# Depthwise convolution as folded products on TensorE, shorter normalisation chains, weight products placed earlier, and a last step in quarters

**Profile.** One profiled execution on the slowest core, in us unless ns is written; L12 is line 12 of the kernel. 1 busy time (PEld: TensorE's weight loads), 2 busy tenths in 40 slices (PEclk: granted clock), 3 DMA queues, 4 the chain that ended last, 5 costly groups with the idle time before them and its releaser, 6 DMA issues. The chain is left out here.

```text
span 161.5 us, 3732 instructions; the slowest of 8 cores (159.8 to 161.5 us)
## 1 busy us (share of the span) xinstructions
PE 147.8 (92%) x1518; PEld 103.6 (64%) x1519; DVE 129.9 (80%) x209; ACT 89.5 (55%) x213; POOL 64.0 (40%) x58
## 2 busy tenths in 40 slices
PE   7999998999999999989879787877999999999992
PEld 2488585688997799668557565553485566444491
DVE  0666699776745995898988869999969999999683
ACT  3154695042536074226078869999799489750020
POOL 7028800006256342402010000509439959699130
PEclk9999999999999999999999789998799999999999
DMA  5781000000000000000000000000000000000002
GB/s 123 196 182 6 4 0 0 6 0 6 4 4 0 4 4 4 0 4 0 0 0 4 0 0 0 4 0 4 0 0 0 2 0 0 0 4 0 0 0 65
DMA packets 5009, 2.55 MB, mean 16 GB/s; under 512 B 2112, under 2 KB 4736, under 8 KB 4992
## 3 DMA queue, kind: packets, MB, share of 16 engines
q1 hardware_dynamic: 4992, 2.31, 6.6%
HBM read 2.05 MB, written 0.26 MB: 14 GB/s over the span
## 5 line engine op out<-in xcount | busy, mean ns | idle before, releaser
L1013 POOL TENSOR_TENSOR arena<-arena,c_sb 128x1024 f32<-128x1024 f32 x15 | 35.1, 2367 | 28.3 <-DVE arena L1287 18.6
L1287 DVE TENSOR_TENSOR_SCAN arena<-arena,PS 128x1024 f32<-128x1024 f32 x16 | 36.0, 2276 | 1.8 <-PE PS L620 1.7
L660 PE MATMUL PS<-arena,tb 128*128 128x512 f32 x64 | 31.4, 622 | 1.0 <-POOL arena L1013 1.0
L476 PEld LDWEIGHTS PS<-work 64*64 64x64 f32 x832 | 27.4, 133 | 4.6 <-issue 3.9
L476 PE MATMUL PS<-work 64*64 64x72 f32 x832 | 29.4, 224 | 0.1
L992 POOL TENSOR_TENSOR work<-work 128x576 f32<-128x576 f32 (+1 forms) x12 | 14.6, 1229 | 33.4 <-DVE work L1127 30.2
L896 ACT ACTIVATE arena<-delta,negA 128x255 f32<-128x255 f32 x64 | 26.7, 502 | 0.0
L660 PEld LDWEIGHTS PS<-arena,tb 128*128 128x128 f32 x64 | 11.5, 197 | 11.4 <-issue 8.8
L740 ACT ACTIVATE work<-work 128x576 f32<-128x576 f32 (+1 forms) x12 | 7.2, 607 | 17.4 <-DVE work L1135 17.4
L627 PE MATMUL PS<-bcs,pick_s 128*128 128x256 bf16 x52 | 9.6, 279 | 3.3 <-ACT c_sb L740 2.0
L1271 DVE TENSOR_TENSOR PS<-PS,du 128x1024 f32<-128x1024 f32 x10 | 11.9, 1219 | 0.6 <-PE PS L627 0.5
(11 more groups left out here) (184 smaller groups left out, 242.8 us busy)
## 6 DMA issues: line engine op xcount, KB each, us to landing
df<-in_dft SPq DMA_DIRECT2D x1, 320.0 KB, 5.0
xin<-in_L_attn_a_x SPq DMA_DIRECT2D x1, 256.0 KB, 3.5
win<-in_L_attn_b_W_in SPq DMA_DIRECT2D x1, 256.0 KB, 4.4
convw_b<-in_L_attn_b_conv_w SPq DMA_DIRECT2D x1, 256.0 KB, 4.5
out_x<-x SPq DMA_DIRECT2D x2, 128.0 KB, 1.9
wqkv<-in_L_attn_a_W_attn SPq DMA_DIRECT2D x1, 192.0 KB, 5.2
tb<-in_tab SPq DMA_DIRECT2D x1, 154.0 KB, 3.2
wout<-in_L_attn_b_W_out SPq DMA_DIRECT2D x1, 128.0 KB, 4.6
```

What stands on the lines that cost most here:

```text
L476: mm = pe.matmul(pairs(b)[h, q, c0:ZC], lhs[b][h, q, 0:NL], rhs[b][h, q, c0:ZC], start=True, stop=True)
L660: mm = pe.matmul(bank(b, 0), ident, hc[b][:, k % 2, :, n, :], start=(k == 0 and n == 0), stop=(k == NU - 1 and n == NQ - 1))
L1013: pool.tensor_tensor(hc[b][:, k % 2].rearrange("p d n t -> p d (n t)"), hst[b][:, k % 2].rearrange("p d n t -> p d (n t)"), c_sb[b][:, k % ...
L1287: dve.tensor_tensor_scan(flat(hst[b][:, k % 2]), flat(dA[b][:, k % 2]), flat(driven(b)), 0.0, ALU.mult, ALU.add).then_inc(E["h_ready"][b], 1)
```

**Timings so far.**

| | us |
|---|---|
| median of 3 runs (163.12 to 163.47) | 163.14 |
| the profiled execution's own time | 163.24 |
| its span, slowest core (the cores: 159.8 to 161.5) | 161.5 |
| TensorE busy in the span | 147.8 (92%) |
| VectorE busy | 129.9 (80%) |
| ScalarE busy | 89.5 (55%) |
| GpSimd busy | 64.0 (40%) |

**Computes.**

```python
# attention: 16 heads of 8, 64 landmarks, P by 6 Newton-like steps
L = softmax(q @ k_l.T); N = softmax(q_l @ k.T)
P = _iterative_inv(softmax(q_l @ k_l.T))
y = (L @ (P @ (N @ v))) @ W_proj
# scan block
x_, res = split(x @ W_in, [256])
x_conv = silu(depthwise_conv(x_, conv_w) + conv_b)      # 4 taps, 256 channels
x_dbl = x_conv @ W_x
delta, Bm, Cm = split(x_dbl, [64, 80])
delta = softplus(delta @ W_dt + b_dt)
y = selective_scan(x_conv, delta, -exp(A_log), Bm, Cm, D)   # 16 states
y = (y * silu(res)) @ W_out
# the layer
x = x + attention(layernorm(x))
x = x + real(ifft(fft(layernorm(x)) @ w)) + bias
x = x + scan_block(layernorm(x))
x = x + real(ifft(fft(layernorm(x)) @ w)) + bias
```

**Modification.**

- Both halves of the convolution are folded products: 8 matmuls for each batch instead of 4 and one of 259 columns; the tap operations on VectorE (convolve) go.
- x arrives a second time already transposed, and W_proj, W_out and part of W_x come transposed by the host. So the transposes of x and of the weights on TensorE go, and about 0.75 MB more is loaded for each core.
- The residual is added in PSUM by a product with the identity; the statistics read PSUM; the bias is added by VectorE instead of GpSimd.
- One scan of four columns for each tile replaces two of the three small Newton operations of each rstd.
- 1/sum of L's rows: ln and exp on ScalarE with one Newton step on VectorE instead of VectorE's reciprocal. The multiplication by 1/sum of K goes to GpSimd.
- The first norm is worked out for each batch by itself. Weight products stand earlier, and the product of W_out and the FFN matrix later (fold_late).
- The last unit's product with C and its sum go in quarters, gate and output product in halves.
- The four ORDER strings and the counts of idle products (IDLE) are redrawn.

```diff
-IDLE = {"x": (9, 1), "xn": (8, 9), "K": (1, 0), "N": (2, 1), "Y0": (0, 0), "square": (0,) * 2 * NITER,
+IDLE = {"x": (14, 0), "xn": (2, 0), "K": (0, 0), "N": (0, 0), "Y0": (0, 0), "square": (0,) * 2 * NITER,
...
+        chains = sb("chains", [P, 4 * B * TT, 9])
+        st = [each(f"st{n}", [P, TT, 6]) for n in range(4)]
+        mv = [each(f"mv{n}", [P, TT, 2]) for n in range(4)]
+        newton = [[chains[:, (B * n + b) * TT:(B * n + b + 1) * TT, :] for b in range(B)] for n in range(4)]
+        rs = [each(f"rs{n}", [P, TT, 4]) for n in range(4)]
...
             def project_y(b, _):
+                pe.wait_ge(I["xT_in"], 16 * B)
+                pe.wait_ge(S["zp_ready"], b + 1)
+                if b == SPARE:
+                    pe.wait_ge(I["late_sb"], 1)
                 keep_busy(bank(b, 3), IDLE["proj"][b])
+                for t in range(TT):
+                    pe.matmul(bank(b, 2)[:, t * C:(t + 1) * C], xT[b][:, t * P:(t + 1) * P], ident,
+                              start=(t == 0), stop=False)
                 pe.wait_ge(S["yT_ready"], b + 1)
-                project(bank(b, 2), (yT[b], wproj[:, :])).then_inc(S["proj_ps"], 1)
+                for t in range(TT):
+                    mm = pe.matmul(bank(b, 2)[:, t * C:(t + 1) * C], yT[b][:, t * P:(t + 1) * P], wproj[:, :],
+                                   start=False, stop=(t == TT - 1))
+                mm.then_inc(S["proj_ps"], 1)
 
...
-                pe.matmul(bank(b, 0)[:, 0:KC - 1 + T], win[:, P:DI], xpT[b][:, :], start=True, stop=True
-                          ).then_inc(S["v1_ps"], 1)
-                for k in range(KC):
-                    mm = pe.matmul(bank(b, 2)[:, 0:T], wconv[:, k, :], xpT[b][:, k:k + T],
-                                   start=(k == 0), stop=(k == KC - 1))
+                for d in range(DT):
+                    for k in range(KC):
+                        mm = pe.matmul(bank(b, 2)[:, d * T:(d + 1) * T], wconv[:, k, d * P:(d + 1) * P],
+                                       xpT[b][:, k:k + T], start=(k == 0), stop=(k == KC - 1))
...
                 else:
-                    pe.wait_ge(E["last_hc"][b], k + 1 - len(POOL_UNITS[b]))
+                    for d in range(DT):
+                        for n in range(NQ):
+                            pe.wait_ge(E["last_hc"][b], NQ * d + n + 1)
+                            mm = pe.matmul(bank(b, 0)[:, d * T:(d + 1) * T], ident, hc[b][:, k % 2, d, n, :],
+                                           start=False, stop=(d == DT - 1 and n == NQ - 1))
+                    mm.then_inc(E["sum_ps"][b], 1)
+                    return
...
             def project_out(b, _):
-                pe.wait_ge(S["ym_ready"], b + 1)
-                rows = [ym[b][:, d, :] for d in range(DT)]
-                project(bank(b, 1), *((rows[d], wout[:, d, :]) for d in range(DT))).then_inc(S["out_ps"], 1)
+                for t in range(TT):
+                    pe.matmul(bank(b, 1)[:, t * C:(t + 1) * C], x2T[b][:, t * P:(t + 1) * P], ident,
+                              start=(t == 0), stop=False)
+                for d in range(DT):
+                    pe.wait_ge(S["ym_ready"], DT * b + d + 1)
+                    for t in range(TT):
+                        mm = pe.matmul(bank(b, 1)[:, t * C:(t + 1) * C], ym[b][:, d, t * P:(t + 1) * P], wout[:, d, :],
+                                       start=False, stop=(d == DT - 1 and t == TT - 1))
+                mm.then_inc(S["out_ps"], 1)
...
             def turn_weights(b, _):
                 pe.wait_ge(I["ffn_in"], 16 * NFFN)
                 pe.wait_ge(I["mamba_in"], 16 * NMAMBA)
-                pe.wait_ge(S["den_ready"], SPARE + 1)
-                pe.wait_ge(S["w_ready"], SPARE + 1)
-                pe.transpose(bank(SPARE, 1)[:, 0:P], wproj[:, :], ident)
-                for d in range(DT):
-                    pe.transpose(bank(SPARE, 1)[:, (1 + d) * P:(2 + d) * P], wout[:, d, :], ident)
-                for d in range(DT):
-                    pe.transpose(bank(SPARE, 0)[0:RK, (2 + d) * P:(3 + d) * P], wx[:, d, 0:RK], ident)
-
-                re, im = bank(SPARE, 0)[:, 0:P], bank(SPARE, 0)[:, P:2 * P]
+                pe.wait_ge(E["NT_out"][SPARE], 2)
+                pe.wait_ge(E["NT_out_v"][SPARE], 2)
+                re, im = bank(SPARE, 2)[:, 0:P], bank(SPARE, 2)[:, P:2 * P]
                 pe.matmul(re, wre[:, :], wave("cos"), start=True, stop=False)
                 pe.matmul(re, wim[:, :], wave("sin"), start=False, stop=True)
                 pe.matmul(im, wim[:, :], wave("cos"), start=True, stop=False)
-                pe.matmul(im, wre[:, :], wave("nsin"), start=False, stop=True).then_inc(I["turned_ps"], 1)
+                pe.matmul(im, wre[:, :], wave("nsin"), start=False, stop=True)
+                for d in range(DT):
+                    mm = pe.matmul(bank(SPARE, 3)[:, d * DI:(d + 1) * DI], wxT[:, d, :], wdt[:, :],
+                                   start=True, stop=True)
+                mm.then_inc(I["turned_ps"], 1)
 
             def fold_back(b, _):
                 pe.wait_ge(I["turned_sb"], 1)
+                pe.wait_ge(S["den_ready"], SPARE + 1)
+                pe.wait_ge(S["w_ready"], SPARE + 1)
                 pe.matmul(bank(SPARE, 0)[:, 0:P], fT[:, 0, :], wave("icos"), start=True, stop=False)
                 pe.matmul(bank(SPARE, 0)[:, 0:P], fT[:, 1, :], wave("insin"), start=False, stop=True
-                          ).then_inc(I["folds_ps"], 1)
-                for d in range(DT):
-                    mm = pe.matmul(bank(SPARE, 1)[:, d * DI:(d + 1) * DI], wxT[:, d, :], wdt[:, :],
-                                   start=True, stop=True)
-                mm.then_inc(I["folds_ps"], 1)
+                          ).then_inc(I["M_ps"], 1)
 
             def fold_projections(b, _):
                 pe.wait_ge(I["M_sb"], 1)
-                pe.matmul(bank(SPARE, 0)[:, 0:P], wprojT, ffnM[:, :], start=True, stop=True)
-                for d in range(DT):
-                    mm = pe.matmul(bank(SPARE, 0)[:, (1 + d) * P:(2 + d) * P], woutT[:, d, :], ffnM[:, :],
+                pe.matmul(bank(SPARE, 0)[:, 0:P], wprojT, ffnM[:, :], start=True, stop=True).then_inc(I["projM_ps"], 1)
+
+            def fold_late(b, _):
+                pe.wait_ge(S["zp_ready"], SPARE + 1)
+                pe.wait_ge(I["M_sb"], 1)
+                for d in range(DT):
+                    mm = pe.matmul(bank(SPARE, 2)[:, d * P:(d + 1) * P], woutT[:, d, :], ffnM[:, :],
...
+            def L_sums(b, _):
+
+                act.wait_ge(S["Ls_ps"], b + 1)
+                act_link(act, act.activation(rsumL[b][:, :], bank(b, 0)[:, 0:T], ACT.Ln))
+                act.activation(rsumL[b][:, :], rsumL[b][:, :], ACT.Exp, scale=-1.0).then_inc(S["rsumL_ready"], 1)
...
+            def K_times(b, _):
+                pool.wait_ge(S["rsumK_ready"], b + 1)
+                pool.tensor_tensor(Kw[b][:, :, 0:NL], Kw[b][:, :, 0:NL], spread(rsumK[b][:, :], NL), ALU.mult
+                                   ).then_inc(S["K_ready"], 1)
...
-            def refine(n, b, r, var):
-
+            def refine(n, b, r, c, var):
+
+                if n == 0 and b == 0:
+                    dve.wait_ge(I["newton_ready"], 2)
+                dve.wait_ge(var_ready[n], b + 1)
+                ins = dve.tensor_scalar(c[:, :, 1], var, EPS, None, ALU.add)
                 dve.wait_ge(rs_ready[n], b + 1)
-                dve_link(dve, dve.scalar_tensor_tensor(out=r[:, 2, :], in0=var, scalar=EPS, in1=r[:, 1, :],
-                                                       op0=ALU.add, op1=ALU.mult))
-                dve_link(dve, dve.tensor_tensor(r[:, 0, :], r[:, 2, :], r[:, 1, :], ALU.mult))
-                dve_link(dve, dve.scalar_tensor_tensor(out=r[:, 3, :], in0=r[:, 0, :], scalar=3.0, in1=r[:, 1, :],
-                                                       op0=ALU.subtract, op1=ALU.mult))
+                dve_link(dve, ins)
+                for t in range(c.shape[1]):
+                    ins = dve.tensor_tensor_scan(r[:, t, :], c[:, t, 0:4], c[:, t, 4:8], 0.0, ALU.mult, ALU.add)
+                dve_link(dve, ins)
 
...
             def L_rows(b, _):
-                dve.wait_ge(S["Ls_ps"], b + 1)
-                dve_link(dve, dve.reciprocal(rsumL[b][:, :], bank(b, 0)[:, 0:T]))
+                dve.wait_ge(S["rsumL_ready"], b + 1)
+                dve_link(dve, dve.tensor_tensor(errL[b][:, :], bank(b, 0)[:, 0:T], rsumL[b][:, :], ALU.mult))
+                dve_link(dve, dve.scalar_tensor_tensor(out=errL[b][:, :], in0=errL[b][:, :], scalar=2.0,
+                                                       in1=rsumL[b][:, :], op0=ALU.subtract, op1=ALU.mult))
 
             def attended(b, _):
                 dve.wait_ge(S["y_ps"], b + 1)
-                dve.tensor_tensor(yT[b][:, :], bank(b, 1)[:, 0:T], rsumL[b][:, :], ALU.mult).then_inc(S["yT_ready"], 1)
-
-            def add_rows(b, dst, src, k, ready, done):
-                dve.wait_ge(S[ready], b + 1)
```

(116 more changed lines are left out.)

174 lines of the change are left out of this document (78 added, 96 removed).

**Effect.** The kernel now needs 2.8% less time.

The changed kernel took 0.9721 of the time before, 95% interval 0.9698 to 0.9745: 158.6 us against 163.15 us.

A forecast was written before the change was run, and what follows sets the result against it. It took VectorE and two batches' crossing chains to bound the crossing, later VectorE's scans and TensorE. 163.1 - 0.7 - 2.0 - 0.7 = 159.7 us; with redrawn orders uncosted it took 159.9 us, range 157.3 to 163.4.

The forecast's parts named there:

- three terms: Gains at the start (0.7 us), in the crossing (2.0 us) and in the tail (0.7 us), subtracted from 163.1 us.
- the crossing: From attention to the scans: 6 us of VectorE saved for both batches, two thirds taken back, 2 us gained.
- the tail: At the end: quarters hide half the gating and output products, the 0.43 us addition leaves the chain; 0.7 us gained.
- The step that failed: In the crossing: about 3 us of VectorE saved per batch, set against more TensorE work and a longer chain.
- The strongest way to the other side: Second batch's eight folded products at the slow clock take 7.2 us, giving 165.0 us; chance of slower overall 0.13.
- The first batch's gate: In the crossing: eight folded products cost about 3.6 us, so this gate starts up to 1 us later.
- The start: First normalisation about 0.7 us sooner, with one batch's statistics feeding its own rstd and a scan for two linked steps.
- The scans stay: After the crossing: the scans themselves were to stay as they were, with no gain counted.
- the bias addition: In the tail: it comes back on VectorE, inside a counted net gain of 0.7 us.

**Why the prediction was right, and where its terms were off.**

The prediction was 159.9 us in a range of 157.3 to 163.4; measured were 158.6. The direction and the range held, but in part by luck: the largest single share of the gain, 2.0 us of TensorE's clock, is in no term of the sum, and two of its three terms were mis-sized, the crossing downwards and the tail upwards.

**The main cause of the measured outcome** is the crossing from attention to the scans, where the second batch's du (delta times u, which its scans wait for) is ready 4.8 us sooner (102.4 instead of 107.2 us). There are two reasons. First, TensorE keeps its fast clock there. Before, the granted clock fell to 0.79 of full speed at 88 to 96 us on most cores, and on the slowest of them to 0.63 at 112 to 116 us; after, it is 1.00 in both. The kernel before with nothing but 17 idle products added in TensorE's gaps took 161.1 us, so that is worth 2.0 of the 4.5 us. Second, 2.5 us come at a held clock, and most of them from work ahead of the second batch's convolution: with the clock held in both kernels du comes 3.6 us sooner, and the second batch's normalisation, which stands before its convolution, already 2.6 us. The reciprocal is the largest measured part: with half of the convolution put back on VectorE the new kernel took 162.1 us, and with the 1.76 us reciprocal put back too 163.7 us, so it is worth 1.6 us, or 1.1 us between cores of the same mean clock.

**What the convolution's move is worth is clock, not VectorE time.** Putting half of it back on VectorE alone cost 3.5 us (162.1 us). With idle products holding the clock it took 159.6 us, so 2.5 of the 3.5 are clock: with four products instead of eight TensorE is done sooner, waits 2.50 us for VectorE instead of 0.67, and the clock falls behind that gap. The other 1.0 us is a VectorE product that took 2.42 us instead of 0.41 beside GpSimd, and which the putting-back itself brought in. With that product's operand left in PSUM, cores whose clock stayed at 1.0 ended at 155.1 and 155.9 us, no later than the new kernel's (155.8 to 157.0 us). Only two cores of one execution show this.

Point by point:

- *The crossing is bound by VectorE and two crossing chains; VectorE loses about 3 us per batch, of which a third (2.0 us in all) is gained.* The size was too small: du comes 4.8 us sooner, of which at most 0.6 stems from the start. The mechanism held for the reciprocal and not for the taps, whose return to VectorE cost nothing measurable at a held clock. The step that failed is the one that counted only work. It left out what TensorE's dips already cost the kernel before: the row of 3.58 us against 1.89 us for the same eight records was read, but as a danger of the new kernel and not as a loss that it could get back.
- *The strongest way to the other side: eight products at the slow clock take 7.2 us and the time is 165.0 us.* It didn't happen in the new order, where they took 3.69 us for each batch. With the convolution moved alone and the orders left as before the time did come out at 164.9 us, and on the slower cores the second batch's products took 5.38 us in a dip. But cores without a dip were also 1.6 us longer than such cores of the kernel before (160.8 against 159.2 us), so what made that kernel slower is the longer run of products on the path. That the redrawn orders are what kept this away in the new kernel is likely but not shown: no run changes the orders alone. The prediction had said that it couldn't cost them.
- *The first batch's gate comes up to 1 us later through the longer run of products.* Right as a price: the gate's inputs take 3.7 us from the first product instead of 2.9, the last tap on VectorE included. In the old orders that price was paid, and u came 1.3 us later. In the new orders the products also start 5.4 us earlier (73.3 instead of 78.7 us).
- *The start gains 0.7 us.* On core 0 0.63 us (6.54 instead of 7.17); on core 4, where the load came later, 0.41 us (7.42 instead of 7.83). What the new kernel waits for there is the load of the table, which ScalarE's first ln needs and which is now issued 0.5 us later (1.74 instead of 1.22 us).
- *The tail gains 0.7 us.* It gained nothing: 13.5 us from the last scan's start to the end against 13.6. The quarters did their part, the last sum ends 2.9 us after the last scan instead of 3.4. But the products with the identity that bring in the residual stand in front of each batch's output product on TensorE (0.61 us each), so the second batch's statistics follow the first's after 1.4 instead of 1.1 us, and the second bias addition (0.39 us) stands between VectorE's last steps, which follow each other without a pause. The prediction named the bias addition but counted a net gain, and it has no term for the identity products.
- *The scans stay.* Yes: sixteen of 2.28 us, and from du to the end 53.5 us against 52.6.

How the 2.5 us at a held clock (161.1 to 158.6) divide is not fully settled. The reciprocal is worth 1.1 to 1.6 of them, measured only in kernels whose clock dipped, and the start at most 0.6; the rest falls to the other parts and the orders, which no run takes apart.

**What to carry to other kernels.**

Before sizing a change, look for stretches in which the granted clock is below 1.0, and price them as something the change can win or lose. A few idle products in the gaps of the old kernel tell how much of a gain is clock. A move of work between engines has no price of its own: the same convolution on TensorE cost 1.7 us in the old orders, and taking half of it back cost 3.5 us in the new ones, and no run shows a part of that for VectorE's time. An experiment that puts work back can bring in a cost of its own, as the 2.42 us product did, so look at the row before naming the cause. And in a tail, an operation taken off the chain and put "behind" it is hidden only if its engine is idle there.

**What the runs showed of the hardware.**

- A VectorE product of two SBUF operands, 128 x 256, took 0.41 us alone and 2.42 us when a GpSimd product over SBUF of 2.35 us had started 0.2 us earlier; with one operand in PSUM it took 0.41 us beside it. The Trainium skill, "SBUF — State Buffer", section "Who interferes with whom", says that a VectorE instruction with two SBUF inputs contends with a GpSimd instruction that reads SBUF, and that the order of issue decides which of the two is blocked. The trace agrees: GpSimd started first, and VectorE's product ended just behind GpSimd's (97.50 and 97.22 us).
- The clock fell in TensorE's busy stretches that came behind gaps, and how long it stayed down differed from core to core of one execution. With half of the convolution back, two cores had the same gap of 2.50 us and fell to a granted clock of 0.50 behind it. One was back at 1.00 by 96 us and ran the next eight records in 1.96 us, the other was still at 0.50 and took 3.75 us. These are the two levels, 2.4 and 1.2 GHz. The gap needn't be that long: in the kernel before, the two gaps in the 2 us ahead of the 3.58 us stretch were 0.64 and 0.56 us, and the longest in the 10 us ahead of it 0.90 us.
- So a metric that takes the slowest of eight cores pays for a dip as soon as one core has it. Over 20 executions of the kernel before, cores at a mean clock of 1.0 spanned 159.1 to 159.8 us and cores at 0.979 spanned 160.3 to 161.8 us; every execution had a core below 1.0, and the times were 162.3 to 163.9 us.
